# Eight adjacency tiles multiplied with the features as weights, in split fp32r parts, in a two-layer graph kernel on eight cores

## The chip, the cores and the metric

The kernel runs on the 8 cores of one Trainium2 chip, the same program on each with its own order of the inputs. The metric is the time of one execution in device microseconds, of the slowest core. A kernel is run several times and its time is the median.

## What is computed

Two graph layers over N = 4096 nodes with 256 features. The first has a two-step linear map (256 to 128 to 256) ahead of the product with the normalized adjacency, the second a linear map behind it.

```
h = max(layernorm(x), 0)
h = (h @ W1.T + b1) @ W2.T + b2
A = adj + eye;  r = rowsum(A) ** -0.5
x = x + (r[:, None] * A * r[None, :]) @ h          # layer 0
h = max(layernorm(x), 0)
d = rowsum(adj) ** -0.5
x = x + relu(((d[:, None] * adj * d[None, :]) @ h) @ W + b)   # layer 1
```

## The kernel before

**Tiles.** The nodes are cut into 8 groups of 512. adj[r, c] is the 512x512 block of group r and group c, laid out with c in the partitions: four slabs of 128 partitions by 512, 1 MB (a "tile" below). Each core computes all of layer 0 (every core needs all rows of x for layer 1) and its own 512 rows of layer 1, which are group 7 in its own numbering. adj passes through 18 slots in SBUF (`tiles` 0 to 12, `more_tiles` 13 to 17); 13 of the 64 tiles are loaded twice. The slots 13 to 17 lie where the buffers of layer 1 (`Yparts`, `hi`) are later.

**Layer 0.** U of a group is relu(layernorm(x)) @ W1.T, 4 x 128 rows by 128 columns, scaled with the layer norm's factor and r; columns 128 and 129 of U hold r and 1, so that a product with adj also gives the sums adj @ r and the row sums. The product with a tile is `multiply` (L730): for each 128 output rows and each of the four slabs a matmul with a 128x128 piece of the tile as weights and U (129 or 130 columns, fp32) as the moving operand: 16 matmuls, each two instructions in the trace, into the PSUM banks 4 and 5, one half of the tile each. VectorE or ScalarE takes each half out and adds it to `acc` before the next product may use the bank (`wait_bank`). The steps are named by row and column: `erow r c` and `row r c` for tiles below the diagonal, as soon as the tile is there, `col r c` for tiles on and above it, `late r` for column 7. U of group c needs all row sums of row c: VectorE adds the tiles of row c which have no product yet (`sum r c`, L495 to L499), folds them (`fold`), TensorE sums over the partitions (`deg c`), VectorE, GpSimd and VectorE compute r (`degA`, `pow0`, `d0`, L542), and `scaleU` (L553) finishes U. So U of group c comes only after row c is loaded and summed.

**Between the layers** for each group in the order 0, 2, 3, 4, 6, 1, 5, 7: `late`, `lateadd`, `turn0` (transpose of acc, 4 matmuls into bank 6), `turned` (ScalarE copies it), `proj` (times W2, banks 7 and 3), `x1`, `stats2`, `norm2`, `relu`.

**Layer 1.** `own g` (L858) multiplies the tile adj[7, g] with the new features, with the features as weights and the tile as the moving operand of 512 columns. Each of the two is split into a high fp32r part and the rest (`yhi`, `ylow`, `ohi` on ScalarE, `olo` on GpSimd, L434, or `olov` on VectorE, L609), and three of the four partial products are summed: 24 matmuls of 128x512 a tile. The rest of the tile is written over the tile in its slot.

**Order.** Nothing is scheduled at run time: every engine and the load queue (SP) follow a list written out by hand (`PE_ORDER`, `DVE_ORDER`, `ACT_ORDER`, `POOL_ORDER`, `LOAD_ORDER`), in order, and wait on semaphores. A load `t r c k` puts tile (r, c) into slot k, and SP waits first until the readers of the tile that was there are done. `x g` loads features for the first layer norm (`mean`, `relu0`, `turn`, `turned0`, `hidden`, `ucopy`), `xa g` loads them again for the end.

Of the kernel before, what the change touches and what calls it, by code (L numbers as in the profile page):

```python
# [36 lines left out]

PE_ORDER = """
turn 0, hidden 0, turn 1, hidden 1, turn 2, hidden 2, turn 3, hidden 3, turn 4, hidden 4, deg 0, turn 5  # L50
hidden 5, col 0 0, erow 1 0, turn 6, erow 3 0, erow 7 0, erow 4 0, erow 6 0, hidden 6, deg 1, erow 2 0
col 0 1, col 1 1, turn 7, erow 5 0, erow 2 1, hidden 7, erow 3 1, deg 2, erow 6 1, erow 5 1, erow 3 2, col 0 2
col 1 2, col 2 2, erow 5 2, erow 7 1, erow 4 1, deg 3, erow 6 2, erow 4 2, col 0 3, col 3 3, col 2 3, row 4 3
col 1 3, deg 4, row 5 3, col 1 4, col 3 4, col 0 4, row 5 4, col 2 4, deg 5, row 6 3, row 6 4, col 0 5
col 3 5, row 6 5, col 1 5, deg 6, row 7 3, col 4 5, col 1 6, col 6 6, row 7 4, bprep, col 3 6, row 7 5
row 7 6, col 0 6, col 5 6, col 2 6, erow 7 2, deg 7, col 5 5, col 4 4, col 2 5, late 0, col 4 6, turn0 0
late 2, proj 0, turn0 2, late 3, proj 2, turn0 3, late 4, proj 3, turn0 4, late 6, proj 4, turn0 6, late 1
own 0, proj 6, turn0 1, late 5, proj 1, late 7, turn0 5, own 2, proj 5, own 3, turn0 7, own 4, proj 7, own 6
own 1, own 5, own 7
"""  # L60
# [851 lines left out]
```

## Time and profile before

| | |
|---|---|
| time, 3 runs | 387.11 us median (386.61 to 387.85) |
| the profiled execution: its time, its span | 386.37 us, 384.8 us (slowest core, core 5) |
| spans of the 8 cores | 381.0 to 384.8 us |
| TensorE busy | 346.0 us (90%) |
| VectorE, ScalarE, GpSimd busy | 205.3 (53%), 107.0 (28%), 91.2 us (24%) |
| moved by DMA | 90.93 MB, 236 GB/s in the mean |

The profile is one execution, taken on the slowest core. Its time is the span from the first to the last instruction and some 1.5 us around it. Busy time counts an engine as busy while an instruction of it runs; matmuls overlap, so the printed duration of one is longer than its share of TensorE's time, and the distance from start to start is what a matmul costs. A line such as L735 stands for all products of the kind. The granted clock is the share of full speed (2.4 GHz) that TensorE was given.

### The profile page before, as it was taken

The numbers are of one execution on the slowest core, as the hardware profiler recorded it, in microseconds if no ns is written. First come the engines' busy times: TensorE is split into PE (matmuls) and PEld (weight loads), VectorE is DVE, ScalarE is ACT, GpSimd is POOL, SyncE is SP. The second block draws the span as 40 slices with busy tenths as digits, with TensorE's granted clock in tenths as the row PEclk, the third lists the DMA queues.
The fourth block names the chain that finished last, engine by engine and source line by source line (L and its number), as shares of the span: only waits on it lengthen the run. The fifth ranks groups of instructions, "written<-read, shape, count | busy, mean of one in ns | idle before, by whom it ended". The sixth has DMA issues, their size and how long they took to land.

```text
span 384.8 us, 7383 instructions; the slowest of 8 cores (381.0 to 384.8 us)
## 1 busy us (share of the span) xinstructions
PE 346.0 (90%) x2610; PEld 331.2 (86%) x2610; DVE 205.3 (53%) x385; ACT 107.0 (28%) x232; POOL 91.2 (24%) x98
## 2 busy tenths in 40 slices
PE   0276878999998999999999999999899999999994
...
PEclk9999996999996999999999999999999999999999
...
GB/s 184 330 338 337 342 329 352 320 336 325 339 341 348 279 295 324 339 289 297 340 345 341 361 256 142 130 111 202 181 232 207 13 208 55 58 164 2 0 0 58
DMA packets 14869, 90.93 MB, mean 236 GB/s; under 512 B 1776, under 2 KB 2800, under 8 KB 4976
## 3 DMA queue, kind: packets, MB, share of 16 engines
...
q14 instruction: 15, 0.12, 0.1%
...
## 4 chain that ended last, share of the span: by engine, by line
PE 81%; DMA 8%; DVE 4%; ACT 3%; issue 3%; SPq 1%; DVEq 0%; ACTq 0%
PE ps L735 58%; DMA tiles<-adj 5%; PE ps L873 4%; PE ps L871 4%; PE ps L872 4%; PE ps L855 4%; PE ps L772 3%; DMA more_tiles<-adj 2%; PE ps L726 2%; PE ps L812 2%; ACT hY L641 1%; DVE rsum L498 1%; PE ps L842 1%; DVE rsum L499 1%; DVE xsum L486 1%
## 5 line engine op out<-in xcount | busy, mean ns | idle before, releaser
L735 PE MATMUL ps<-U,tiles 128*128 128x129 f32 (+1 forms) x1696 | 199.4, 278 | 2.0 <-DVE acc L569 1.8
L735 PEld LDWEIGHTS ps<-U,tiles 128*128 128x128 f32 x1696 | 196.3, 194 | 2.8 <-issue 2.5
L679 ACT ACTIVATE hi<-tiles 128x1024 fp32r<-128x1024 f32 x16 | 16.6, 1051 | 155.2 <-PE ps L735 145.1
L569 DVE TENSOR_TENSOR acc<-acc,ps 128x258 f32<-128x258 f32 x56 | 23.2, 422 | 64.0 <-PE ps L735 63.8
L418 POOL TENSOR_TENSOR power<-degree,half_neg 128x4 f32<-128x4 f32 x8 | 8.1, 1008 | 152.5 <-DVE degree L519 152.5
L735 PE MATMUL ps<-U,more_tiles 128*128 128x129 f32 (+1 forms) x352 | 41.1, 275 | 0.0
L735 PEld LDWEIGHTS ps<-U,more_tiles 128*128 128x128 f32 x352 | 40.2, 191 | 0.2
L726 PE MATMUL ps<-ident,hY 128*128 128x128 f32 x64 | 12.8, 368 | 24.3 <-ACT hY L641 21.4
L726 PEld LDWEIGHTS ps<-ident,hY 128*128 128x128 f32 x64 | 10.5, 193 | 25.4 <-issue 25.4
L772 PE MATMUL ps<-W1s,turned 128*128 128x128 f32 x128 | 26.4, 391 | 5.4 <-ACT turned L654 5.4
L772 PEld LDWEIGHTS ps<-W1s,turned 128*128 128x128 f32 x128 | 24.7, 296 | 7.4 <-issue 7.4
L498 DVE TENSOR_TENSOR rsum<-rsum,tiles 128x1024 f32<-128x1024 f32 x19 | 23.2, 1222 | 6.8 <-DMA tiles<-adj 6.2
L871 PE MATMUL ps<-hi,Yparts 128*128 128x512 f32 x64 | 25.6, 400 | 0.0
L434 POOL TENSOR_TENSOR low<-tiles,hi 128x1024 fp32r<-128x1024 f32 x6 | 15.3, 2547 | 41.8 <-PE ps L735 37.1
L873 PE MATMUL ps<-low,Yparts 128*128 128x512 f32 x64 | 24.9, 390 | 0.0
L872 PE MATMUL ps<-hi,Yparts 128*128 128x512 f32 x64 | 24.9, 389 | 0.0
L499 DVE TENSOR_TENSOR rsum<-rsum,tiles 128x1024 f32<-128x1024 f32 x19 | 23.3, 1225 | 2.0
L447 POOL TENSOR_TENSOR xs<-xs,rsum 128x1024 f32<-128x1024 f32 x8 | 19.0, 2377 | 11.5 <-ACT rsum L689 11.5
L689 ACT ACTIVATE rsum<-b2s,ds 128x256 f32<-128x256 f32 x32 | 13.6, 496 | 28.7 <-POOL ds L441 28.7
L529 DVE TENSOR_TENSOR acc<-acc,ps 128x260 f32<-128x260 f32 x22 | 9.1, 423 | 17.6 <-PE ps L735 17.4
L591 DVE SCALAR_TENSOR_TENSOR xs<-ps,U,xs 128x256 f32<-128x256 f32 x32 | 13.7, 478 | 6.0 <-PE ps L855 5.5
L705 ACT ACTIVATE hY<-xs,ln_bias,ln_scale 128x256 f32<-128x256 f32 x32 | 16.5, 587 | 0.0
...
## 6 DMA issues: line engine op xcount, KB each, us to landing
...
```

The costliest lines, as they stand in the source:

```text
L447: nc.gpsimd.tensor_tensor(xs[:, i % X_RING], xs[:, i % X_RING], bias2, ALU.add).then_inc(x_b2, 1)
L498: then(nc.vector.tensor_tensor(rsum[:, :, :], rsum[:, :, :], tile[:, 0:2], ALU.add))
L499: last = nc.vector.tensor_tensor(rsum[:, :, :], rsum[:, :, :], tile[:, 2:4], ALU.add)
L569: nc.vector.tensor_tensor(acc[:, at, 0:COL_ONE], acc[:, at, 0:COL_ONE], ps[:, 4 + half, 0:2 * UW].rearrange("p (b n) -> p b n", b=2)[:, :, ...
L679: nc.scalar.activation(hi[:, place], half_tile(stay[0], half)[0], ACT.Copy).then_inc(hi_ok, 1)
L705: last = nc.scalar.activation(hY[:, i % 2, b], xs[:, i % X_RING, b], ACT.Relu, bias=ln_bias[:, i % 2, b:b + 1], scale=ln_scale[:, i % 2, b ...
L726: last = nc.tensor.transpose(ps[:, bank, at:at + P], src[:, 2 * half + b, f * P:(f + 1) * P], ident[:, :])
L735: last = nc.tensor.matmul(ps[:, bank, b * UW + cols.start:b * UW + cols.stop], tile[:, j, at:at + P], operand(j), start=opens and b == 0 a ...
L772: last = nc.tensor.matmul(ps[:, BANK_H, b * HID:(b + 1) * HID], turned[:, b // 2, at:at + P], W1s[:, f], start=f == 0, stop=f == KF - 1)
L871: nc.tensor.matmul(ps[:, f, :], Yhi, high[:, j], start=first, stop=False)
L872: nc.tensor.matmul(ps[:, f, :], Ylo, high[:, j], start=False, stop=False)
L873: last = nc.tensor.matmul(ps[:, f, :], Yhi, low_half[:, j], start=False, stop=final)
```

## The change

- The tiles (0, c) and (1, c) with c = 3 to 6, eight tiles above the diagonal, are no longer multiplied by `col`. A new TensorE step `split r c` takes U of group c as the weights and the tile as the moving operand of 512 columns, both split in fp32r parts, and sums three of the four partial products: 12 matmuls of 128x512 a tile. The results of the four splits of a row stay in one PSUM bank, 6 for row 0 and 7 for row 1, transposed compared with `acc`.
- `uhi c` (ScalarE) and `ulo c` (VectorE) make the parts of U; `shi r c` (ScalarE) and `slo r c` (GpSimd) those of the tile, a half each, the low part over the tile in its slot. (`slov`, the same on VectorE, is written but stands in no list.)
- `smul r c` (VectorE) sums the four slabs of the tile weighted with r into `weighted`, four passes of 128x512, because the product with column 128 (r) is missing from a split; `late 0` and `late 1` get four more matmuls of two columns with `weighted` as weights.
- `hold r` (ScalarE) copies the bank out after the last split of a row, and for groups 0 and 1 `turned` moves to VectorE and adds the held sum.
- Memory: the parts of U and of the tile use the places of `xs`, `hY` and `turned`, so SP's `xa`, ScalarE's `relu` and others get waits for the splits; `b2s` moves onto `W1s`, so the late weights wait for the last hidden.
- All five orders are new. On the load queue the tiles of row 0 come first, and x 5, x 6 and x 7 much later; 75 tile loads in place of 77. On TensorE `deg 0` stands after turn 1, and turn and hidden 7 after `deg 3`.

```diff
 PE_ORDER = """
...
+turn 0, hidden 0, turn 1, deg 0, hidden 1, col 0 0, erow 1 0, erow 3 0, erow 7 0, erow 6 0, turn 2, hidden 2
+turn 3, deg 1, erow 4 0, col 0 1, hidden 3, erow 2 0, col 1 1, erow 2 1, turn 4, erow 5 0, erow 3 1, hidden 4
+erow 6 1, deg 2, erow 5 1, erow 3 2, col 0 2, turn 5, col 1 2, hidden 5, col 2 2, turn 6, erow 5 2, hidden 6
+erow 4 1, erow 7 1, deg 3, erow 6 2, turn 7, erow 4 2, hidden 7, col 3 3, split 0 3, col 2 3, row 4 3, split 1 3
+deg 4, row 5 3, col 3 4, col 2 4, row 5 4, row 6 4, split 0 4, deg 5, row 6 3, col 3 5, row 6 5, split 1 4
+deg 6, col 4 5, row 7 6, row 7 5, col 6 6, row 7 3, col 3 6, col 2 6, split 0 5, col 5 6, row 7 4, erow 7 2
+split 1 5, col 5 5, deg 7, col 4 4, split 0 6, col 4 6, col 2 5, late 0, split 1 6, late 2, bprep, turn0 0
...
 DVE_ORDER = """
...
+mean 7, degA 3, eadd 6 2, d0 3, scaleU 3, smul 0 3, eadd 4 2, d1 3, ulo 3, sum 4 7, add 3 3, smul 1 3, sum 4 5
+sum 4 6, sum 4 4, fold 4, add 2 3, degA 4, d0 4, scaleU 4, smul 0 4, add 3 4, d1 4, ulo 4, sum 5 7, radd 4
+smul 1 4, sum 5 6, sum 5 5, fold 5, add 2 4, degA 5, radd 5, d0 5, scaleU 5, d1 5, sum 6 7, sum 6 6, fold 6
+add 3 5, ulo 5, degA 6, d0 6, scaleU 6, radd 6, smul 0 5, add 4 5, add 6 6, smul 1 6, add 3 6, add 2 6, sum 7 7
+smul 1 5, fold 7, add 5 6, smul 0 6, ulo 6, eadd 7 2, d1 6, add 5 5, degA 7, radd 7, d0 7, add 4 4, scaleU 7
...
 POOL_ORDER = """
...
+norm 4, pow1 3, pow0 3, loop 3, slo 0 3, slo 1 3, pow0 4, pow1 4, slo 0 4, norm 5, pow0 5, pow1 5, loop 4
+norm 6, loop 5, slo 1 4, pow0 6, loop 6, slo 0 5, pow1 6, slo 1 5, norm 7, slo 0 6, pow0 7, slo 1 6, olo 0 1
...
 LOAD_ORDER = """
...
+x 1, weights, x 0, t 0 1 1, t 0 5 12, t 0 4 11, t 0 0 5, t 1 5 10, t 0 6 15, t 0 3 13, t 0 7 9, t 0 2 8, t 4 0 4
+x 2, t 3 0 7, t 1 0 6, t 1 1 3, t 1 2 0, t 7 0 2, x 3, t 1 7 12, t 1 6 16, x 4, t 6 0 9, t 1 3 5, t 1 4 6
+t 2 3 10, t 2 1 12, t 2 6 7, t 2 0 2, t 5 0 9, t 2 7 4, t 2 4 1, t 2 2 2, t 3 1 4, t 6 1 3, t 2 5 12, t 5 1 9
...
+xa 2, t 4 7 8, more, t 7 0 9, t 0 7 7, xa 0, t 7 5 10, xa 3, t 1 7 5, t 2 7 0, t 3 7 12, t 7 1 7, t 5 7 0, xa 4
...
+SPLIT_BANK = {0: 6, 1: 7}
+FIRST_SPLIT = 3
...
+                if kind == "slo":
+                    r, c = step[1:]
+                    pool.wait_ge(weighted_ok, 4 * nth["smul", r, c])
+                    for half in range(2):
+                        tile, low_half = half_tile(last_stay(r, c)[0], half)
+                        pool.wait_ge(tile_hi_ok, 2 * nth["shi", r, c] + half - 1)
+                        nc.gpsimd.tensor_tensor(low_half, tile, tile_hi[:, half].bitcast(F32), ALU.subtract
+                                                ).then_inc(tile_lo_ok, 1)
...
+                if kind == "smul":
...
+                    for q in range(QB):
+                        if step == weighted_of[r][0] and q == 0:
+                            last = nc.vector.tensor_scalar(weighted[:, r], slot(stay[0])[:, q], d0_of(c, q), None, ALU.mult)
+                        else:
+                            dve.wait_ge(weighted_ok, 4 * (nth[step] - 1) + q)
+                            last = nc.vector.scalar_tensor_tensor(out=weighted[:, r], in0=slot(stay[0])[:, q],
+                                                                  scalar=d0_of(c, q), in1=weighted[:, r],
+                                                                  op0=ALU.mult, op1=ALU.add)
+                        last.then_inc(weighted_ok, 1)
...
+                if kind == "split":
+                    r, c = step[1:]
+                    pe.wait_ge(Ulo_ok, nth["ulo", c])
...
+                    for half in range(2):
+                        wait_tile_low(pe, r, c, half)
+                        low_half = half_tile(last_stay(r, c)[0], half)[1]
+                        for j in range(2):
+                            nb = 2 * half + j
...
+                            Uhi, Ulo = parts_of(c)[:, 0, nb], parts_of(c)[:, 1, nb]
+                            nc.tensor.matmul(ps[:, SPLIT_BANK[r], :], Uhi, tile_hi[:, half, j], start=first, stop=False)
+                            nc.tensor.matmul(ps[:, SPLIT_BANK[r], :], Ulo, tile_hi[:, half, j], start=False, stop=False)
+                            last = nc.tensor.matmul(ps[:, SPLIT_BANK[r], :], Uhi, low_half[:, j], start=False, stop=final)
+                        last.then_inc(unit_ps, 1)
```

## Rows read from the trace of the kernel before

**Rows 1.** The profile's page: the span, and the span in 40 equal slices.

```profile
span 384.8 us, 7383 instructions; the slowest of 8 cores (381.0 to 384.8 us)
...
PE   0276878999998999999999999999899999999994
...
PEclk9999996999996999999999999999999999999999
...
GB/s 184 330 338 337 342 329 352 320 336 325 339 341 348 279 295 324 339 289 297 340 345 341 361 256 142 130 111 202 181 232 207 13 208 55 58 164 2 0 0 58
```

**Rows 2.** TensorE timeline, 117 to 290 us: start, duration (us), line, operation, count.

```profile
117.13 1.43 PE L812 MATMUL ps<-pick_one,folded 128*128 128x2 f32 x8 [2.17 <-DVE folded L505]
...
154.08 0.95 PE L812 MATMUL ps<-pick_one,folded 128*128 128x2 f32 x8
...
165.71 14.46 PE L735 MATMUL ps<-U,tiles 128*128 128x129 f32 x128
180.01 0.95 PE L812 MATMUL ps<-pick_one,folded 128*128 128x2 f32 x8
...
275.59 14.54 PE L735 MATMUL ps<-U,tiles 128*128 128x129 f32 x128 [1.82 <-DVE acc L569]
```

**Rows 3.** Timeline of VectorE, first 116 us: waits for transfers.

```profile
61.27 1.22 DVE L486 TENSOR_REDUCE xsum<-xs 128x4 f32<-128x1024 f32 x1 [1.17 <-DMA xs<-x]
...
113.46 1.22 DVE L498 TENSOR_TENSOR rsum<-rsum,tiles 128x1024 f32<-128x1024 f32 x1 [2.45 <-DMA tiles<-adj]
114.79 1.23 DVE L499 TENSOR_TENSOR rsum<-rsum,tiles 128x1024 f32<-128x1024 f32 x1
```

**Rows 4.** Stretches: busy PE, PEld, DVE, ACT, POOL; granted clock, DMA share, GB/s.

```profile
120.00:125.00 5.00, 5.00 (x28) 5.00 (x27) 0.42 (x1) 0.00 (x0) 1.45 (x2) 0.56 1.02 346
125.00:130.00 5.00, 5.00 (x47) 5.00 (x46) 2.88 (x8) 0.00 (x0) 2.50 (x3) 1.00 0.93 275
```

**Rows 5.** The chain of waits, in order of time: start, duration (us), what.

```profile
72.38 0.87 PE ps L726 x8
...
87.58 1.78 PE ps L772 x16
89.37 0.79 PE ps L812 x8
```

**Rows 6.** Timeline of TensorE at the end: products with fp32r parts.

```profile
360.34 0.39 PE L871 MATMUL ps<-hi,Yparts 128*128 128x512 f32 x1
...
361.02 0.39 PE L871 MATMUL ps<-hi,Yparts 128*128 128x512 f32 x1
...
375.75 0.39 PE L873 MATMUL ps<-low,Yparts 128*128 128x512 f32 x1
```

**Rows 7.** Groups by line and form: busy time, mean ns of one.

```profile
L498 DVE TENSOR_TENSOR rsum<-rsum,tiles 128x1024 f32<-128x1024 f32 x19 | 23.2, 1222 | 6.8 <-DMA tiles<-adj 6.2
...
L679 ACT ACTIVATE hi<-tiles 128x1024 fp32r<-128x1024 f32 x16 | 16.6, 1051 | 155.2 <-PE ps L735 145.1 <-PE ps L873 10.1
...
L434 POOL TENSOR_TENSOR low<-tiles,hi 128x1024 fp32r<-128x1024 f32 x6 | 15.3, 2547 | 41.8 <-PE ps L735 37.1 <-ACT hi L679 4.6
...
L505 DVE TENSOR_TENSOR folded<-rsum 128x512 f32<-128x512 f32 x8 | 5.5, 691 | 0.9 <-DVE rsum L499 0.7
```

**Rows 8.** Timeline of VectorE beside the next group's.

```profile
182.97 0.17 DVE L542 SCALAR_TENSOR_TENSOR U<-degree,power 128x4 f32<-128x4 f32 x1 [0.46 <-POOL power L418]
...
227.85 1.18 DVE L542 SCALAR_TENSOR_TENSOR U<-degree,power 128x4 f32<-128x4 f32 x1 [0.46 <-POOL power L418]
...
363.37 1.22 DVE L609 TENSOR_TENSOR low<-tiles,hi 128x1024 fp32r<-128x1024 f32 x1
```

**Rows 9.** Timeline of GpSimd in the same two stretches.

```profile
227.71 1.29 POOL L425 TENSOR_TENSOR acc<-acc,U 128x520 f32<-128x520 f32 x1
...
363.91 2.94 POOL L434 TENSOR_TENSOR low<-tiles,hi 128x1024 fp32r<-128x1024 f32 x1 [3.12 <-ACT hi L679]
```

More of the change, by code:

```diff
@@ L49 @@
 PE_ORDER = """
[L50 to L54, printed above, removed]
```

179 lines of the change are left out of this document (130 added, 49 removed).

## The prediction

> **What bounds the kernel now.** I read the page first: TensorE is busy nine tenths in nearly every slice from the seventh on, and transfers run at about 340 GB/s up to the 23rd slice, so both are near their limit for the first 60% of the span and TensorE alone after it [rows 1]. Then the timeline of TensorE: its steps follow one another without a gap from the seventh slice on, except at `deg 2` (2.17 us, released by VectorE's `fold 2`) and at `col 4 4` (1.82 us) [rows 2]. `fold 2` was late because the last new tile of row 2, `t 2 5`, landed at 113.46 [rows 3]. After that idle the granted clock was 0.56 up to 125, near the lower of the two levels (1.2 of 2.4 GHz), with 28 matmul records in 5 us where the next 5 us hold 47 [rows 4]. So the first third is set by transfers, the rest by the sum of TensorE's steps. VectorE and GpSimd are far from full; they matter only where TensorE waits for them.
>
> **Durations.** Four tile steps take 180.01 - 165.71 = 14.30 us, so one fp32 step is 3.58 us [rows 2]. In the products with split parts three matmuls of 512 columns take 361.02 - 360.34 = 0.68 us, 0.227 us each [rows 6]; their printed 390 ns overlap. A warm turn takes 0.87 us, a hidden 1.78, a deg 0.79 [rows 5].
>
> **Part 1, up to `deg 3`.** Moved: the row 0 tiles and `deg 0` come first, x 5, x 6 and x 7 and their steps come later. From the two landings in [rows 3] and the bytes ahead of them in the list (18.5 MB for x 6, 35.8 MB for `t 2 5`) a transfer lands about 7 us (later 8) after its bytes at 340 GB/s. In the new list `t 6 0` has 21.6 MB up to its end: 63.6 + 6.9 = 70.4 us. TensorE gets `col 0 0` some 17 us earlier than now, but then runs out of tiles and waits for this one; that early start is worth nothing by itself. From `erow 6 0` to `deg 2` lie 9 tile steps, three turns, three hiddens and `deg 1`: 41.1 us. I add 2.4 for a low clock after the idle (bounds 0 and 3.9: the present kernel loses 3.9 in all between `deg 2` and `deg 3`, below) and 1.7 for the two hand-overs turn, ScalarE, hidden without a tile step in between: `deg 2` at about 115.7. The other condition, `t 2 5` with 35.3 MB instead of 35.8, lands 1.5 us earlier than 113.46 and with one tile's sums and the fold (3.7 us, as 113.46 to 117.13 now) gives 115.7 too. There is then hardly an idle before `deg 2`. From there to `deg 3`: 0.8 + 8 x 3.58 + 5.3 (turns and hiddens 5 and 6) = 34.7, `deg 3` at 150.4. Now the stretch holds 9 tile steps, 33.0 us of work, and takes 154.08 - 117.13 = 37.0; the 3.9 are the low clock. Part 1: 150.4 - 154.08 = -3.7 us.
>
> **Part 2, TensorE's own work from `deg 3` on.** Eight `col` steps become `split` steps: 12 x 0.227 = 2.72 instead of 3.58, 8 x -0.86 = -6.9. Four more matmuls with two columns in `late 0` and `late 1` each: nearest row is a deg, 0.8 each, +1.6 (bounds 0.4 and 2.4). Turn 7 and hidden 7 now lie behind `deg 3`: +2.65. The idle at `col 4 4` [rows 2] goes, since `deg 7` and `add 5 5` are farther apart: -1.8. bprep only moves. Part 2: -4.5. The Trainium skill (TensorE: Matmul & The Clock Gate, Back-to-back issue gap) gives a sustained 131 ns for 512 columns and 81 ns for 128; by that a split saves about 1.0 us instead of 0.86 and the eight 1.3 us more. The rows here show 227 and 112 ns and decide.
>
> **Part 3, what feeds the splits.** Per tile VectorE does `smul`: four passes of 128x512. Nearest is the 128x512 tensor_tensor, 0.69 [rows 7], with 0.1 between dependent ones (114.79 - 113.46 - 1.22) [rows 3]: 3.2 us, 25 for eight (bounds 2.0 each, if the first is quicker, and 3.6). `ulo` adds 4 x 0.69, the eight `add` steps fall away. ScalarE: sixteen `shi` halves of 1.05, with room. GpSimd: sixteen `slo` halves of 2.35 to 2.55 [rows 7]. By totals all of it is hidden. But VectorE and GpSimd stop each other: `L542`, 0.17 us elsewhere, took 1.18 us at 227.85 and ended with GpSimd's `L425` (227.71 + 1.29); `L434` at 363.91 took 2.94 instead of 2.35, as long as VectorE's `L609` (363.37 + 1.22) still ran [rows 8, 9]. Whether a waiting GpSimd half starts in the 0.1 us gap between two sums or after all of them no row shows; where TensorE needs both, the sum of the two durations is the same. The Trainium skill (SBUF — State Buffer, Who interferes with whom) says that a VectorE instruction with two SBUF inputs and a reading GpSimd one exclude each other for the whole instruction, by order of start; the trace agrees, and this rule speaks against the change. `sum`, `ulo` and `smul` (but for one pass a row) have two SBUF inputs.
>
> Walked from `deg 3` at 150.4. mean 7 stands ahead of `degA 3`, `pow1 3` ahead of `pow0 3`: U of group 3 at 156.4. `smul 0 3`, with `loop 3` (1.3) in between, ends at 160.1, `slo 0 3` at 165.0; `ulo 3` comes behind it, 165.7, where `split 0 3` was due at 164.8: 0.9 us. Then `sum 4 7`, `add 3 3` (167.8), `smul 1 3` (171.1). Now three tile sums (8.0), `fold 4` (0.7) and the two halves of `slo 1 3` (4.7) exclude each other, and `split 1 3` and `deg 4` need them all: 171.1 + 13.4 = 184.5. `deg 4` was due at 150.4 + 26.9 = 177.3 or so. Stall so far: 7.0. Without the exclusion it would be 0.6.
>
> From `deg 4` to `deg 5` TensorE needs 21.4 us. VectorE: U of group 4 after 4.2 (`L542` comes 182.97 - 180.01 = 3.0 behind the start of `deg 4` [rows 2, 8], then 1.2 more), `smul 0 4` to 7.4, `slo 0 4` to 12.2 with `ulo 4` behind it 13.0, `sum 5 7`, `radd 4`, `smul 1 4` to 18.3, two sums and fold to 24.4: a stall of 3.0. At `split 1 4` the halves of `slo 1 4` wait for `loop 4`, `loop 5` and the sums of row 6: 2.5 (bounds 0 and 4). Later `slo` steps stand beside column steps only and I price them at nothing; VectorE's one-input adds from PSUM hide them, and the price is 2.4 a half if a sum or `smul` falls beside it. After the idle of some 5 us at `deg 4` the clock falls as in [rows 4]; what that costs (3 us) is inside the wait at `deg 5`.
>
> New waits with nobody late: xa 3 waits for `split 1 5`, and `t 1 7`, `t 2 7`, `t 3 7` are queued behind it on SP; they are issued by 275 or so, 8 us or more before their late steps. bprep and turn0 0 wait for `hold`, done 1.4 us earlier. `own 2` now follows `own 0` at once and needs `olo 2 1` on GpSimd, which I find ready some 2 us early: 0, at worst 2.
>
> **Sum.** -3.7 - 4.5 + 7.0 + 3.0 + 2.5 = +4.3 us on the profiled execution: span 384.8 [rows 1], its time 386.37, so 390.7. That execution is 0.74 under the median 387.11; on the median I expect 391.4.
>
> **Rivals.** (1) *Faster: VectorE and GpSimd do not stop each other in the sums* (GpSimd finds time between them, or each sum goes on): stalls of 0.6 in place of 12.5, -7.6 us, 379.5. For it: in the present kernel no sum is ever longer than its 1.23 us; against: sums have no large GpSimd operation beside them there, and [rows 8, 9] show both directions. Chance 0.28, 377 to 383. (2) *Half*: the walk is right but smul's first pass is short and halves of `slo` fall into VectorE's waits for column steps, so that deg 4 is 3 us late and `deg 5` on time: 383 to 388.5, chance 0.20. (3) *Worse*: the low clock. TensorE idles twice before 70 us and at `deg 4`; if each costs the full 3.9 and the end chain (`olo 2 1`) comes 2 late, 395 to 400; it decides if the clock is at the lower level for over 5 us after 70 us. Chance 0.08. (4) *It doesn't do what it says*: if a matmul in a split took its printed 0.39 us, a split would take 4.7 us and the change would cost 9 us on TensorE; [rows 6] rule that out for the same shape, chance 0.02, within (3).
>
> **Chances.** Forecast 0.42 (388 to 395). A run of this kernel can tell about 0.3%, 1.2 us, from no change. Faster: (1) and 0.07 of (2), 0.35. Same, 385.9 to 388.3: 0.11 of (2), 0.12. Slower: 0.53. The range 380 to 396 leaves out the lower part of (1) and (3). The forecast's own range is 388 to 395.
>
> **What would show it.** Right: `slo` rows on GpSimd (subtraction of `tile_hi`) of more than 2.4 us, or sums on VectorE of 2 to 3.6 us, beside each other; TensorE idle before the second split and `deg 4` of about 6 us, released by `fold` or GpSimd's low; `deg 3` at 150. Wrong: sums at 1.22 while a `slo` runs, and `deg 4` near 178, then rival 1; `deg 3` at 154 or later, then part 1; three split matmuls taking other than 0.68 us, then part 2.

## The result, and the profile after

The changed kernel takes 403.9 us at the median (402.4 to 413.6), the kernel before, run beside it on the same chip, 386.9 (384.3 to 388.0): ratio 1.0446, 95% interval 1.0418 to 1.0475. Some executions of any kernel here fall into a slower state of the chip, as the one of 413.6 did, and every ratio in this text is taken from the others. The direction was right, the size was not: +4.3 us was forecast, and the profiled executions show a span of 402.3 against 384.8, +17.5.

The page of the changed kernel: the span, then busy times, then the span in 40 slices.

```profile
span 402.3 us, 7241 instructions; the slowest of 8 cores (398.6 to 402.3 us)
...
PE 338.5 (84%) x2466; PEld 317.2 (79%) x2466; DVE 249.0 (62%) x407; ACT 124.8 (31%) x252; POOL 137.1 (34%) x114
...
PE   0520578799999999994998799999999999897995
...
POOL 1100120013005001651534834066416695757320
PEclk9999998969999999997899999999999999998999
DMA  6999999986999998889169672599453120210001
```

Against [rows 1], TensorE has a hole at the 19th slice (`deg 4`) and weaker slices at the 22nd and 23rd (before `deg 6`) and near the end. TensorE's digits fill the middle and hide small idles, so the next view is its timeline, the rows that begin a `deg` step (`L927`) or follow an idle.

```profile
119.38 1.02 PE L927 MATMUL ps<-pick_one,folded 128*128 128x2 f32 x8 [0.79 <-DVE folded L542]
...
155.16 0.95 PE L927 MATMUL ps<-pick_one,folded 128*128 128x2 f32 x8
...
182.99 0.47 PE L885 MATMUL ps<-tile_hi,Uparts 128*128 128x512 f32 x1 [1.17 <-POOL low L471]
188.92 1.84 PE L927 MATMUL ps<-pick_one,folded 128*128 128x2 f32 x8 [4.31 <-DVE folded L542]
214.14 1.02 PE L927 MATMUL ps<-pick_one,folded 128*128 128x2 f32 x8 [1.28 <-DVE folded L542]
227.03 0.47 PE L885 MATMUL ps<-tile_hi,Uparts 128*128 128x512 f32 x1 [0.84 <-POOL low L471]
229.82 0.47 PE L885 MATMUL ps<-tile_hi,Uparts 128*128 128x512 f32 x1 [1.18 <-POOL low L471]
231.28 0.95 PE L927 MATMUL ps<-pick_one,folded 128*128 128x2 f32 x8
```

`deg 3` at 155.16 answers to 154.08 in [rows 2]; to `deg 4` it takes 33.8 us instead of 25.9, and the releasers alternate between VectorE's `folded` and GpSimd's `low`. Beside each other, VectorE (`L532`, `L535`, `L536`: the sums) and GpSimd (`L471`: the low part of a split tile, two halves in a row):

```profile
169.16 3.40 DVE L532 TENSOR_TENSOR rsum<-tiles 128x1024 f32<-128x1024 f32 x1
...
176.10 1.22 DVE L535 TENSOR_TENSOR rsum<-rsum,tiles 128x1024 f32<-128x1024 f32 x1
177.42 3.19 DVE L536 TENSOR_TENSOR rsum<-rsum,tiles 128x1024 f32<-128x1024 f32 x1
180.72 3.21 DVE L535 TENSOR_TENSOR rsum<-rsum,more_tiles 128x1024 f32<-128x1024 f32 x1
184.03 1.23 DVE L536 TENSOR_TENSOR rsum<-rsum,more_tiles 128x1024 f32<-128x1024 f32 x1
```

```profile
166.26 5.21 POOL L471 TENSOR_TENSOR more_low<-more_tiles,tile_hi 128x1024 fp32r<-128x1024 f32 x2 [2.48 <-DVE weighted L655]
176.39 6.45 POOL L471 TENSOR_TENSOR low<-tiles,tile_hi 128x1024 fp32r<-128x1024 f32 x2 [4.92 <-DVE weighted L655]
```

A sum takes 1.22 us, or 3.2 to 3.4 where a GpSimd half of about 2.35 gets in ahead of it; GpSimd's two halves take 6.45 where 4.7 is their own time. Three sums of this stretch are stretched (and two later ones, at 200.74 and 222.56). The adds from PSUM, with one SBUF input, are not. Two of them behind `deg 4`, each beside GpSimd's halves of `slo 0 4`:

```profile
197.83 0.42 DVE L606 TENSOR_TENSOR acc<-acc,ps 128x258 f32<-128x258 f32 x1 [0.19 <-PE ps L826]
...
199.62 0.42 DVE L606 TENSOR_TENSOR acc<-acc,ps 128x258 f32<-128x258 f32 x1 [1.36 <-PE ps L826]
...
197.85 5.18 POOL L471 TENSOR_TENSOR low<-tiles,tile_hi 128x1024 fp32r<-128x1024 f32 x2 [4.20 <-DVE weighted L655]
```

The end is the third place. TensorE, from the first `turn0` to the last products (single matmul rows and the steps between are left out):

```profile
341.52 0.47 PE L989 MATMUL ps<-hi,Yparts 128*128 128x512 f32 x1 [0.32 <-POOL low L463]
...
351.52 0.47 PE L989 MATMUL ps<-hi,Yparts 128*128 128x512 f32 x1 [1.26 <-DVE low L679]
...
367.74 3.53 PE L973 MATMUL ps<-W2s,turned 128*128 128x256 f32 x8 [2.85 <-ACT turned L786]
...
388.27 0.47 PE L989 MATMUL ps<-hi,Yparts 128*128 128x512 f32 x1 [0.63 <-DVE Yparts L639]
...
395.22 3.69 PE L999 MATMUL ps<-Wl1s,turned 128*128 128x256 f32 x16 [1.22 <-DVE turned L683]
```

The kernel before has no idle in this stretch but the last 1.22. What makes the 2.85, seen on the queues of ScalarE and GpSimd:

```profile
363.33 1.71 ACT L759 ACTIVATE rsum<-b2s,ds 128x256 f32<-128x256 f32 x4 [4.93 <-POOL xs L484]
364.95 2.06 ACT L796 ACTIVATE hY<-xs,ln_bias,ln_scale 128x256 f32<-128x256 f32 x4
366.91 0.58 ACT L786 ACTIVATE turned<-ps 128x512 f32<-128x512 f32 x1
```

```profile
356.56 2.01 POOL L492 TENSOR_TENSOR rstd<-var_eps,half_neg 128x4 f32<-128x4 f32 x1 [6.27 <-DVE var_eps L516]
358.71 0.84 POOL L493 TENSOR_TENSOR ln_scale<-rstd,d 128x4 f32<-128x4 f32 x1
359.69 0.99 POOL L494 TENSOR_TENSOR ln_bias<-mean_neg,ln_scale 128x4 f32<-128x4 f32 x1
360.64 0.20 POOL L478 TENSOR_TENSOR ds<-acc,U 128x4 f32<-128x4 f32 x1
360.80 2.39 POOL L484 TENSOR_TENSOR xs<-xs,rsum 128x1024 f32<-128x1024 f32 x1
```

`turned 7` (366.91) stands behind `b2a 7` (363.33), which waits for `b2 5` (360.80), which stands behind `norm2 1` (356.56) and `ds 7`.

One core's trace is a poor ruler here: at `deg 3` the eight cores lie between 150.2 and 154.1 us before and 150.7 and 155.2 after. This table has the median over the eight cores of each stretch, from the starts of the steps in every core's timeline of TensorE (`t0` is `turn0 0`, `fin` the last products); the lines below it are the experiments that follow. `ratio` is to the kernel before on the same chip.

| kernel | deg 3 at | 3 to 4 | 4 to 5 | 5 to 6 | 6 to 7 | 7 to t0 | t0 to fin | ratio |
|---|---|---|---|---|---|---|---|---|
| before | 152.7 | 25.9 | 22.5 | 22.4 | 44.2 | 20.8 | 87.4 | 1 |
| changed | 152.3 | 34.1 | 25.3 | 17.7 | 45.9 | 25.6 | 92.4 | 1.0446 |
| e1 | 152.5 | 27.7 | 21.9 | 14.6 | 45.9 | 25.6 | 92.4 | 1.0106 |
| e2 | 152.3 | 34.4 | 33.3 | 17.2 | 45.9 | 25.6 | 92.1 | 1.0643 |
| e3 | 153.1 | 28.9 | 22.6 | 15.5 | 49.7 | 26.4 | 89.7 | 1.0271 |
| e4 | 154.2 | 33.8 | 25.4 | 17.5 | 45.9 | 25.6 | 92.4 | 1.0479 |
| e5 | 151.9 | 33.8 | 29.2 | 17.6 | 45.9 | 25.6 | 92.4 | 1.0516 |
| e7 | 152.5 | 31.0 | 24.7 | 17.7 | 46.0 | 25.6 | 92.0 | 1.0342 |
| e8 | 151.9 | 33.8 | 29.2 | 17.4 | 52.1 | 28.6 | 90.2 | 1.0818 |
| e9 | 152.6 | 28.9 | 22.6 | 15.5 | 48.3 | 25.6 | 91.1 | 1.0235 |
| e10 | 151.4 | 33.8 | 25.4 | 17.5 | 45.9 | 25.6 | 89.2 | 1.0342 |
| e11 | 152.0 | 28.8 | 22.6 | 15.5 | 46.0 | 25.6 | 87.9 | 1.0077 |
| e12 | 152.6 | 25.9 | 22.5 | 22.4 | 46.8 | 20.7 | 88.6 | 1.0171 |
| e14 | 155.8 | 26.2 | 22.5 | 22.4 | 46.8 | 17.3 | 88.6 | 1.0004 |
| e15 | 158.1 | 33.8 | 25.4 | 17.7 | 45.9 | 25.6 | 90.9 | 1.0541 |
| e16 | 153.6 | 25.9 | 22.5 | 22.4 | 46.8 | 17.3 | 88.6 | 1.0045 |
| e17 | 152.1 | 25.9 | 22.5 | 22.4 | 44.1 | 17.3 | 88.6 | 0.9935 |

After less before, from these medians: -0.4 by `deg 3`, +6.2 from `deg 3` to `deg 6`, +6.5 to `turn0 0`, +5.0 in the end. Work also moved across these lines, so a stretch is best read against an experiment with the same order.

### The profile page after: what moved, and what is told of

It is laid out like the page before. It is cut to its first block, busy times and chain, and to the rows that moved or that the text cites. A ratio compares the mean times of both kernels' runs of the same rounds, so it can differ in the third digit from the quotient of the medians.

```text
span 402.3 us, 7241 instructions; the slowest of 8 cores (398.6 to 402.3 us)
## 1 busy us (share of the span) xinstructions
PE 338.5 (84%) x2466; PEld 317.2 (79%) x2466; DVE 249.0 (62%) x407; ACT 124.8 (31%) x252; POOL 137.1 (34%) x114
## 4 chain that ended last, share of the span: by engine, by line
PE 43%; DVE 20%; DMA 16%; issue 9%; POOL 7%; ACT 2%; SPq 1%; DVEq 1%; POOLq 0%; ACTq 0%
PE ps L826 31%; DMA tiles<-adj 11%; DMA more_tiles<-adj 5%; DVE rsum L535 5%; DVE rsum L536 4%; PE ps L973 3%; PE ps L927 2%; DVE weighted L655 2%; DVE Yparts L639 2%; POOL low L471 2%; POOL rstd L492 1%; DVE stats L508 1%; PE ps L868 1%; POOL xs L484 1%; PE ps L885 1%
## 5 line engine op out<-in xcount | busy, mean ns | idle before, releaser
L826 PE MATMUL ps<-U,tiles 128*128 128x130 f32 (+1 forms) x1696 | 201.1, 279 | 4.4 <-ACT acc L740 2.1
L606 DVE TENSOR_TENSOR acc<-acc,ps 128x258 f32<-128x258 f32 x40 | 16.3, 420 | 41.9 <-PE ps L826 41.8
L535 DVE TENSOR_TENSOR rsum<-rsum,tiles 128x1024 f32<-128x1024 f32 x23 | 28.1, 1223 | 11.7 <-DMA tiles<-adj 10.7
L927 PE MATMUL ps<-pick_one,folded 128*128 128x2 f32 x64 | 10.4, 284 | 28.2 <-DVE folded L542 28.2
L927 PEld LDWEIGHTS ps<-pick_one,folded 128*128 128x128 f32 x64 | 10.3, 242 | 29.8 <-issue 29.7
L536 DVE TENSOR_TENSOR rsum<-rsum,tiles 128x1024 f32<-128x1024 f32 x23 | 31.0, 1349 | 2.4
L711 ACT ACTIVATE hY<-xs,mean 128x256 f32<-128x256 f32 x32 | 13.6, 497 | 59.1 <-DVE mean L524 59.1
L471 POOL TENSOR_TENSOR more_low<-more_tiles,tile_hi 128x1024 fp32r<-128x1024 f32 x8 | 19.9, 2509 | 26.8 <-DVE weighted L655 21.2
L989 PE MATMUL ps<-hi,Yparts 128*128 128x512 f32 x64 | 25.6, 400 | 2.2 <-DVE low L679 1.3
L471 POOL TENSOR_TENSOR low<-tiles,tile_hi 128x1024 fp32r<-128x1024 f32 x8 | 22.4, 2819 | 11.6 <-DVE weighted L655 11.6
L749 ACT ACTIVATE hi<-tiles 128x1024 fp32r<-128x1024 f32 x16 | 16.7, 1050 | 20.8 <-PE ps L887 13.4
L776 ACT ACTIVATE tile_hi<-more_tiles 128x1024 fp32r<-128x1024 f32 x8 | 8.2, 1054 | 42.8 <-DMA more_tiles<-adj 22.9
L868 PE MATMUL ps<-W1s,turned 128*128 128x128 f32 x128 | 19.3, 314 | 1.7 <-ACT turned L724 1.7
L463 POOL TENSOR_TENSOR low<-tiles,hi 128x1024 fp32r<-128x1024 f32 x6 | 15.3, 2558 | 15.5 <-ACT hi L749 15.5
```

The costliest lines, as they stand in the source:

```text
L471: nc.gpsimd.tensor_tensor(low_half, tile, tile_hi[:, half].bitcast(F32), ALU.subtract).then_inc(tile_lo_ok, 1)
L535: then(nc.vector.tensor_tensor(rsum[:, :, :], rsum[:, :, :], tile[:, 0:2], ALU.add))
L536: last = nc.vector.tensor_tensor(rsum[:, :, :], rsum[:, :, :], tile[:, 2:4], ALU.add)
L749: nc.scalar.activation(hi[:, place], half_tile(stay[0], half)[0], ACT.Copy).then_inc(hi_ok, 1)
L826: last = nc.tensor.matmul(ps[:, bank, b * UW + cols.start:b * UW + cols.stop], tile[:, j, at:at + P], operand(j), start=opens and b == 0 a ...
L868: last = nc.tensor.matmul(ps[:, BANK_H, b * HID:(b + 1) * HID], turned[:, b // 2, at:at + P], W1s[:, f], start=f == 0, stop=f == KF - 1)
```

## The experiments

Against the changed kernel's 1.0446, one hundredth of the ratio is 3.9 us. Intervals are 0.002 to 0.005 either way.

**e1, GpSimd's work taken away.**

```diff
-nc.gpsimd.tensor_tensor(low_half, tile, tile_hi[:, half].bitcast(F32), ALU.subtract
+nc.gpsimd.tensor_tensor(low_half[:, :, 0:32], tile[:, :, 0:32],
+                        tile_hi[:, half, :, 0:32].bitcast(F32), ALU.subtract
...
-nc.tensor.matmul(ps[:, SPLIT_BANK[r], :], Uhi, low_half[:, j], start=False, stop=final)
+nc.tensor.matmul(ps[:, SPLIT_BANK[r], :], Uhi, tile_hi[:, half, j], start=False, stop=final)
```

> The changed kernel with GpSimd's subtraction of the split tiles cut to 32 of 512 columns; the third matmul of a split reads the high part again (same shape), so the low part is left out of the product. Everything else stands. Theory (VectorE's operations with two SBUF inputs and GpSimd's subtraction stop each other): deg 3 to deg 4 falls from 33.8 us to 27 to 28, deg 4 to deg 5 from 25.2 to 21.4 to 22, deg 5 to deg 6 from 17.1 to 14.3, no sum over 1.3 us in this stretch; about 13 us faster than the changed kernel, 390 to 392. Rival (VectorE's own added work, smul and ulo, makes fold late): deg 3 to deg 4 stays over 31 us, and the whole gains under 4 us.

Measured 1.0106 (1.0073 to 1.0138), 13.2 us faster. The kernel leaves the low part of the tile out of the product. VectorE does the same work as in the changed kernel, and `deg 3` to `deg 6` falls from 77.1 to 64.2 us (sums of the table's medians). The sums of the changed kernel's 177.42 and 180.72 are here

```profile
174.81 1.23 DVE L537 TENSOR_TENSOR rsum<-rsum,tiles 128x1024 f32<-128x1024 f32 x1
176.14 1.23 DVE L536 TENSOR_TENSOR rsum<-rsum,more_tiles 128x1024 f32<-128x1024 f32 x1
```

So the stall of the middle is 77.1 - 64.2 = 12.9 us, and it is GpSimd's subtraction, not VectorE's own added work. e1 takes away GpSimd's own 4.7 us a tile together with what they do to VectorE; for `deg 4` the changed kernel's rows tell the two apart. There TensorE waits for VectorE's fold (4.31 us), VectorE's queue has no idle of more than 0.17 us from 165.97 to that fold, and four of its operations in between are longer than alone: `d1 3` by 1.8 us and three sums by 2.2, 2.0 and 2.0. The end's 92.4 does not move: that is another cause.

**e2, the subtraction of four tiles on VectorE.**

```diff
-smul 0 3, eadd 4 2, d1 3, ulo 3, sum 4 7, add 3 3, smul 1 3, sum 4 5
+smul 0 3, slov 0 3, eadd 4 2, d1 3, ulo 3, sum 4 7, add 3 3, smul 1 3, slov 1 3, sum 4 5
...
-smul 0 4, add 3 4, d1 4, ulo 4, sum 5 7, radd 4, smul 1 4, sum 5 6
+smul 0 4, slov 0 4, add 3 4, d1 4, ulo 4, sum 5 7, radd 4, smul 1 4, slov 1 4, sum 5 6
```

> The changed kernel with the subtraction of the first four split tiles (0 3, 1 3, 0 4, 1 4) on VectorE, right behind the tile's smul, instead of on GpSimd. Theory (exclusion): what GpSimd did in 2.35 to 2.5 us a half VectorE does in 1.22 and nothing is stretched; TensorE needs both anyway, so deg 4 comes about 4 us earlier (stall 3 instead of 6.9), deg 5 and split 1 4 lose most of theirs: 8 to 10 us faster than the changed kernel, 393 to 396. Rival (VectorE is what is full): 4 x 2.4 = 9.8 us more on VectorE ahead of the folds make deg 4 up to 5 us later and the whole 3 to 8 us slower, 405 to 410.

Measured 1.0643, 7.6 us slower, as the rival has it, but not for its reason. Two halves take 2.36 us on VectorE, as expected. VectorE's row of the fourth:

```profile
214.02 2.58 DVE L665 TENSOR_TENSOR low<-tiles,tile_hi 128x1024 fp32r<-128x1024 f32 x2 [7.73 <-ACT tile_hi L776]
```

`slov 1 4` waits for a high part that ScalarE may make only when TensorE has done `split 0 4`; the sums of row 5 stand behind it, and TensorE waits 8.6 us at `deg 5`. `slov 0 3` in the same way held `eadd 4 2` (3.1 us at `col 3 3`). The mechanism held and the placing was wrong; e7 mends it.

**e7, the same, placed behind what TensorE waits for, and only three tiles** (against e2; `slo 1 4` is GpSimd's again).

```diff
-smul 0 3, slov 0 3, eadd 4 2
+smul 0 3, eadd 4 2, slov 0 3
...
-smul 0 4, slov 0 4, add 3 4
+smul 0 4, add 3 4, slov 0 4
...
-smul 1 4, slov 1 4, sum 5 6
+smul 1 4, sum 5 6
```

> As e2, mended: VectorE subtracts for 0 3, 1 3 and 0 4 only, behind eadd 4 2 and add 3 4, so that no add that TensorE waits for stands behind it; slo 1 4, whose high part waits for split 0 4, stays on GpSimd. Theory (exclusion, and in e2 the place in VectorE's queue spoiled it: 3.1 us at col 3 3, 7.7 us of VectorE idle in front of slov 1 4): deg 3 to deg 4 at 30 to 31.5 us instead of 33.8, deg 4 to deg 5 at 23 to 24 instead of 25.2; 3 to 6 us faster than the changed kernel. Rival (work moved to VectorE costs there what it saves, whatever its place): within 1.5 us of the changed kernel or slower.

Measured 1.0342, 4.0 us faster than the changed kernel: `deg 3` to `deg 4` 31.0, `deg 4` to `deg 5` 24.7.

**e3, all splits back to column steps; e9, only the four early ones.**

In e3 no `smul`, `ulo`, `uhi`, `shi`, `slo` or `hold` is left in any order, and each `add` stands ahead of the next step that needs its bank. A piece of TensorE's order:

```diff
-col 3 3, split 0 3, col 2 3, row 4 3, split 1 3
+col 3 3, col 0 3, col 2 3, row 4 3, col 1 3
```

> The changed kernel's orders, loads, slots and early start, with the eight splits put back to plain column steps at the same places (smul, ulo, uhi, shi, slo, hold gone, the adds back on VectorE, turned 0 and 1 on ScalarE). TensorE's own work grows by 8 x 0.83 less the 1.5 of the folded matmuls, 5.2 us; the stalls before deg 4, deg 5 and split 1 4 (13.6) go. Theory (the loss comes from what feeds the splits): 8 us faster than the changed kernel, 394 to 396, and deg 3 to deg 4 at 28 to 29. Rival (the new orders themselves cost the time): within 3 us of the changed kernel or slower. Nothing in it touches part 1: deg 3 stays at 155.

> The changed kernel with the first four splits (0 3, 1 3, 0 4, 1 4) put back to plain column steps and the last four kept. Theory (all the stall is made by the four early ones, which stand beside the sums; the late four are free): deg 3 to deg 4 at 30.3 at most (four matmul steps longer: 28.6 of work), deg 4 to deg 5 and deg 5 to deg 6 with under 1 us of stall: TensorE +3.3, stalls -13, so 9 to 10.5 us faster than the changed kernel, and about 3 faster than with no split at all. Rival (late slo steps cost as much): like e3, 6 to 7.5 us faster.

e3 1.0271, 6.8 us faster than the changed kernel; e9 1.0235, 8.2 faster, a little short of its 9 to 10.5 (1.4 us of idle at `col 4 5`, where `add 1 4` stood behind `degA 6`). With not one split left, the new orders are still 10.5 us slower than the kernel before. That had no place in my prediction, which put the whole loss on what feeds the splits.

**e4 and e5, part 1.** e4 moves one step, e5 changes slot numbers alone.

```diff
-erow 7 0, erow 6 0, turn 2, hidden 2, turn 3, deg 1, erow 4 0
+erow 7 0, erow 4 0, erow 6 0, turn 2, hidden 2, turn 3, deg 1
```

```diff
-t 2 7 4, t 2 4 1, t 2 2 2, ... t 2 5 12
+t 2 7 14, t 2 4 17, t 2 2 1, ... t 2 5 14
```

> The changed kernel with erow 4 0 ahead of erow 6 0 instead of behind deg 1; its tile landed long before. Theory (in part 1 the transfers stood still from 73.9 to 88.9 because tile t 2 7 waits for the slot that erow 4 0 reads, and the rest of row 2 came late for it): transfers go on at 72 to 74, deg 1 within 1.5 us of 80.9, deg 2 at 114 to 116.5 instead of 119.4, deg 3 at 151 to 152.5; 3 to 5 us faster than the changed kernel. Rival (the low clock behind the idle at deg 1 or transfers at their limit set it): deg 2 stays within 1 us of 119.4, and the whole within 1.2 us.

> The changed kernel with other slot numbers only: slots 14 and 17, which stand empty until loads 54 and 43 of its list, take t 2 7 and t 2 4, and the later loads take the slot that is free earliest. Theory (in part 1 the queue of loads stands still from 73.9 to 88.9 us behind a slot that TensorE's erow 4 0 still reads, and goes on at TensorE's pace after it): t 2 5 lands at about 112 instead of 115.7, deg 2 at 115.5 to 116.5, deg 3 at 151 to 152.5, and the whole is 3 to 4.5 us faster than the changed kernel. Rival (TensorE's own work with the low clock sets deg 2): within 1.2 us of it.

e4: 1.0479, no gain. `erow 4 0` had covered the time in which U of group 1 is made: without it TensorE idles 3.7 us behind `deg 1` and the clock falls. e5: 1.0516, 2.7 us slower. Its transfers are repaired; the stretch of 98 to 102 us in the windows of the changed kernel and of e5 (columns as in [rows 4]; the last is GB/s):

```profile
98.00:102.00 4.00, 4.00 (x39) 4.00 (x38) 0.89 (x3) 4.00 (x14) 0.00 (x0) 1.00 0.53 152
```

```profile
98.00:102.00 4.00, 4.00 (x38) 4.00 (x37) 2.57 (x4) 3.91 (x14) 0.00 (x0) 1.00 1.01 340
```

and yet `deg 3` comes 0.4 us earlier, not 2.7 to 4. From `deg 1` to `deg 3` e5 gains 1.4 us (70.3 against 71.7 between the medians), but its `deg 1` comes 1.0 later, for a reason that stays open. So that standstill of the transfers cost 1.4 us at most. The loss of e5 is my own later slots: TensorE waits for tiles 2.4 us at 177.2 and 4.2 at 209.5.

**e15, TensorE kept at work in its idles.**

```diff
-erow 7 0, erow 6 0, turn 2, hidden 2, turn 3, deg 1
+erow 7 0, warm 24, erow 6 0, turn 2, hidden 2, turn 3, warm 12, deg 1
```

> The changed kernel with 24 small products of the identity (128x128, into unused columns of bank 3) in TensorE's idle time ahead of erow 6 0 and 12 ahead of deg 1. Theory of the low clock (TensorE's idle before 70 and before 81 us is what brings the clock to its lower level, and its cost is in part 1's miss): erow 6 0 takes 3.8 us instead of up to 5.5, the two steps behind deg 1 7.3 instead of 9.8, deg 3 on the median core 1 to 2.5 us earlier than 152.3. Rival (the wait for the tile and the fold set it, and TensorE catches up nothing): deg 3 and the whole within 1 us of the changed kernel.

```profile
70.70 5.52 PE L911 MATMUL ps<-ident 128*128 128x128 f32 x48
...
85.43 2.84 PE L911 MATMUL ps<-ident 128*128 128x128 f32 x24
88.11 0.95 PE L927 MATMUL ps<-pick_one,folded 128*128 128x2 f32 x8
```

Measured 1.0541, slower. The filler took 8.4 us, more than the idle; `deg 1` came 5.8 us later than in the changed kernel, and `deg 3` 5.8 later too (158.1 against 152.3). From 70 us to `deg 3` nothing takes such a delay back: this stretch goes at the pace of TensorE's own steps, and what feeds it comes later with it (on five cores `deg 2` still waits 0.6 to 2.4 us for `fold 2`). The clock stayed up: the step behind the filler took 3.75, and the two steps behind `deg 1` take 7.6 us on all eight cores, where the changed kernel has 9.05 to 9.82 on four of its cores. Yet `deg 1` to `deg 2` took 35.2 us on the median core, against 35.7 in the changed kernel and 34.7 to 35.2 in the seven kernels that share its part 1 (e1, e2, e3, e7, e9, e10, e11). So on the median core the low clock costs about 0.5 us there, within the spread of these kernels, and not the up to 3.9 of my bounds.

**e8, the end's low halves made earlier.** The tiles of splits 0 6 and 1 6 in the first 13 slots, and

```diff
-shi 0 6, shi 1 6, ohi 0 1, hold 0, hold 1, b2a 0, ohi 0 0                      (ScalarE)
+shi 0 6, ohi 0 1, ohi 0 0, shi 1 6, ohi 2 0, ohi 2 1, hold 0, hold 1, b2a 0
...
-pow0 7, slo 1 6, olo 0 1, ds 0                                                 (GpSimd)
+pow0 7, olo 0 1, slo 1 6, olo 2 0, olo 2 1, ds 0
```

> As e5, and the tiles of splits 0 6 and 1 6 sit in the first 13 slots, so that the memory of the five others is free after split 1 5 instead of split 1 6; ScalarE makes ohi 0 1 and 0 0 ahead of shi 1 6 and ohi 2 0, 2 1 right behind it, GpSimd the low halves of 0 1, 2 0, 2 1 before turn0 0. Theory (the end stage loses 7 us because three of GpSimd's 2.35 us halves and the hi halves were pushed into it): from turn0 0 to the end of own 7 84 to 86 us instead of 90.9; with e5's gain 8 to 10 us faster than the changed kernel. Rival (the end's own order, b2a 7 ahead of turned 7, makes it): 90 us stay, and only e5's gain is seen.

Measured 1.0818. The whole says nothing, since the new slots make tiles and adds late (`deg 6` to `turn0 0` 80.7 instead of 71.5). In the end stretch itself the idles at 341 and 351 are gone and it takes 90.2 instead of 92.4; the wait before `proj 7` stays. Both theories had a part.

**e10, three places in the end's queues; e11, e9 with them.**

```diff
-x1 1, olov 4 0, stats2 1, ylow 6, lateadd 7   (VectorE)
+x1 1, lateadd 7, olov 4 0, stats2 1, ylow 6
-norm2 1, ds 7, b2 5                           (GpSimd)
+ds 7, b2 5, norm2 1
-b2a 7, relu 1, turned 7                       (ScalarE)
+turned 7, b2a 7, relu 1
```

> The changed kernel with three places in the end's queues changed: lateadd 7 right behind x1 1 on VectorE, ds 7 and b2 5 ahead of norm2 1 on GpSimd, turned 7 ahead of b2a 7 on ScalarE. Theory (of the 7.8 us that the end stage, turn0 0 to the last products, takes beyond its 84.6 of work, 4.3 at proj 7 are made by this queueing: ds 7 stands behind norm2 1 and lateadd 7, and turned 7 behind b2a 7 that waits for them): the idle of 2.9 before proj 7 and the low clock behind it (1.5) go, turn0 0 to the last products takes 87.5 to 88.5 instead of 92.4, 4 to 5 us faster than the changed kernel. Rival (the chain to ylow 7 is late in any case and takes the time back at own 7): 1 to 2 us faster.

> e9 (four late splits, four early ones as column steps) with e10's three moves and add 1 4 ahead of degA 6. If the parts add: e9's 1.0235 less 4 to 5 us and less the 1.4 us idle at col 4 5 gives 1.007 to 1.011 against the kernel before. Rival (they take turns at the same chain): 1.015 or more.

e10 1.0342, 4.0 us faster than the changed kernel, the end at 89.2; e11 1.0077 (1.0048 to 1.0106). The parts add, e11 within its forecast, and of the changed kernel's 17 us 14.3 are accounted for by four splits taken back and four queue places.

**e12, e14, e16, e17, late splits in the kernel before.** The kernel before keeps its start, loads and end; splits 0 5, 1 5, 0 6 and 1 6 go behind `deg 6`.

```diff
-col 0 5, col 3 5, row 6 5, col 1 5, deg 6, row 7 3, col 4 5, col 1 6, col 6 6, row 7 4, bprep, col 3 6
-row 7 5, row 7 6, col 0 6, col 5 6, col 2 6, erow 7 2, deg 7, col 5 5, col 4 4
+col 4 5, col 3 5, row 6 5, col 5 5, deg 6, row 7 3, split 0 5, col 6 6, split 1 5, row 7 4, split 1 6, col 3 6
+row 7 5, row 7 6, split 0 6, col 5 6, col 2 6, erow 7 2, deg 7, bprep, col 4 4
```

> The kernel before with its own start, loads, slots and end orders, and only the four late splits (0 5, 1 5, 0 6, 1 6) put in, all behind deg 6; col 4 5 and col 5 5 go ahead of deg 6 in their place. Here VectorE and GpSimd stand idle (8.6 and 1.8 us busy of 39 between 231 and 270 us), so smul and slo have room. Theory (a split pays what its matmuls save where both feeding engines are idle): TensorE 4 x 0.83 less 1.5 for the folded matmuls, less the 1.8 us idle at col 4 4: 3 to 4 us faster than the kernel before, ratio 0.989 to 0.993. Rival (the slo halves and the late ohi push the end stage as in the changed kernel): 1.00 to 1.015.

Measured 1.0171, the rival's side. `olo 2 1` stood ahead of `pow1 6` on GpSimd and waited for `erow 7 2`; VectorE's `degA 7` behind `d1 6` waited with it, and the adds behind that:

```profile
275.95 2.35 POOL L461 TENSOR_TENSOR low<-tiles,hi 128x1024 fp32r<-128x1024 f32 x1 [19.77 <-PE ps L824]
278.26 1.02 POOL L447 TENSOR_TENSOR power<-degree,half_neg 128x4 f32<-128x4 f32 x1
```

e14 mends this and one place in the loads:

```diff
-loop 6, slo 1 5, slo 1 6, slo 0 6, olo 2 1, pow1 6, olo 2 0, norm 7, olo 0 1, pow0 7
+pow1 6, loop 6, slo 1 5, slo 1 6, slo 0 6, norm 7, olo 0 1, pow0 7, olo 2 1, olo 2 0
...
-t 2 5 12, t 7 4 1
+t 7 4 1, t 2 5 12
```

> e12 with two queue places mended: on GpSimd pow1 6, norm 7 and pow0 7 stand ahead of olo 2 1 and olo 2 0 (in e12 olo 2 1 waited 19.8 us for erow 7 2, with pow1 6 behind it, and VectorE's d1 6 and degA 7 behind that: 3.8 us of TensorE idle at deg 7), and in the list of loads t 2 5, which waits for split 0 5, stands behind t 7 4 (1.9 us idle and 1.9 of low clock at row 7 4). Theory (the splits themselves pay here): deg 6 to deg 7 at 44 us instead of 46.7, deg 7 to turn0 0 at 16.5 to 17 instead of 20.8, the end 88.6 as in e12: 6 to 7 us faster than e12, ratio to the kernel before 0.988 to 0.994. Rival (other waits come up in their place): over 0.997.

1.0004 (0.9984 to 1.0024): `deg 7` to `turn0 0` fell to 17.3 as expected, `deg 6` to `deg 7` did not (46.8). VectorE's `smul` beside GpSimd's halves:

```profile
235.69 5.43 DVE L653 SCALAR_TENSOR_TENSOR weighted<-tiles,U,weighted 128x512 f32<-128x512 f32 x4
...
241.70 7.02 DVE L653 SCALAR_TENSOR_TENSOR weighted<-more_tiles,U,weighted 128x512 f32<-128x512 f32 x4
```

Four passes of 0.82 alone are 3.3 us. e16 sets two tile steps between the splits, e17 repairs what that did to the loads:

```diff
-split 0 5, col 6 6, split 1 5, row 7 4, split 1 6, col 3 6, row 7 5, row 7 6, split 0 6, col 5 6, col 2 6
+split 0 5, col 6 6, row 7 4, split 1 5, col 3 6, row 7 5, split 1 6, row 7 6, col 5 6, split 0 6, col 2 6
...
-shi 0 5, shi 1 5, uhi 6
+shi 0 5, uhi 6, shi 1 5
```

```diff
-t 7 4 1, t 2 5 12, t 7 6 2, more, t 5 7 8, t 7 7 6, t 7 2 3
+t 7 4 1, t 7 7 6, t 2 5 12, t 7 6 2, more, t 7 2 3, t 5 7 8
```

> e14 with the four splits farther apart (two tile steps between them where there were one or none) and uhi 6 ahead of shi 1 5 on ScalarE. In e14 smul 1 6 and 0 6 took 5.4 and 7.0 us beside GpSimd's halves instead of 2.9 to 3.3, and splits 1 5, 1 6 and their second halves waited 0.3, 0.5 and 1.2 us for GpSimd. Theory (what is left of the loss is the exclusion with too little distance between splits): no idle in front of a split, deg 6 to deg 7 at 44 to 45 us instead of 46.75, ratio to the kernel before 0.993 to 0.997. Rival (new waits in the loads behind the later splits, or the spread between cores hides it): 0.998 or more.

> e16 with t 7 7 ahead of t 2 5 and t 7 2 ahead of t 5 7 in the list of loads. In e16 no split waited, but t 7 7 stood behind t 5 7, whose slot split 1 6 now frees later: it landed at 263.5, sum 7 7 held VectorE's queue with add 5 6 behind it, and TensorE idled 3.4 us on the slow cores. Theory (with that gone the four splits' saving is left): deg 6 to deg 7 at 44.7 to 45 us on all cores instead of 44.7 to 49.4, ratio to the kernel before 0.992 to 0.996. Rival (the saving is smaller than the spread): 0.997 to 1.001.

e16 1.0045: no split waits any more, but `t 7 7` does, 3.4 us on the slow cores. e17 0.9935 (0.9913 to 0.9957), `deg 6` to `deg 7` at 44.1 on every core: 2.5 us faster than the kernel before, and the fastest kernel of this study. The exclusion is still there; with the distance TensorE no longer waits for it. Two of e17's four `smul`:

```profile
232.44 7.12 DVE L653 SCALAR_TENSOR_TENSOR weighted<-tiles,U,weighted 128x512 f32<-128x512 f32 x4
...
240.14 5.50 DVE L653 SCALAR_TENSOR_TENSOR weighted<-more_tiles,U,weighted 128x512 f32<-128x512 f32 x4
```

## Why the prediction was right in direction and wrong in size

**Part 1 (-3.7 forecast; -0.4 on the median core, +1.1 on the profiled ones): failed, for three reasons that add to 3.3.** The landing at 70.4 was right (`erow 6 0` at 70.01), and `deg 2`, forecast at 115.7, is at 116.3 on the median core (0.6). From there to `deg 3` I counted 34.7; it takes 36.0 (1.3). The third is the base: I subtracted 154.08, the slowest of eight cores, from a count made for a core without mishap; the median core before is at 152.7 (1.4). The changed kernel's slowest core loses 2.9 more. e15 shows what sets it, TensorE's own steps from 70 us on, and e5 that the transfers are worth 1.4 at most. That `deg 2` came within 0.6 is luck in part: the 2.4 for a low clock before it were not that. Behind `deg 1` three cores lose 1.5 to the low clock (35.70 from `deg 1` to `deg 2`, against 34.16 on core 4, which keeps the full clock and waits for nothing), and three others wait 1.2 to 1.5 for VectorE at full clock instead.

**Part 2 (-4.5): held.** A split was forecast at 2.72 us; no printed 390 ns counted in full, so rival 4 fell. The spacing of the changed kernel's own split matmuls:

```profile
257.33 0.48 PE L885 MATMUL ps<-tile_hi,Uparts 128*128 128x512 f32 x1
...
258.11 0.39 PE L885 MATMUL ps<-tile_hi,Uparts 128*128 128x512 f32 x1
...
258.80 0.39 PE L885 MATMUL ps<-tile_hi,Uparts 128*128 128x512 f32 x1
...
259.48 0.39 PE L885 MATMUL ps<-tile_hi,Uparts 128*128 128x512 f32 x1
...
260.17 10.90 PE L826 MATMUL ps<-U,tiles 128*128 128x129 f32 x96
```

The whole split is 260.17 - 257.33 = 2.84 us; three matmuls take 0.68 or 0.69, 0.23 each. The Trainium skill (TensorE: Matmul & The Clock Gate, Back-to-back issue gap) has a sustained 131 ns for 512 columns and an isolated gap near 216; these rows lie by the second. From `deg 3` to `deg 6` e1 takes 64.2 us where the walk had 75.1 - 12.5 = 62.6: this part is 1.6 short.

**Part 3 (+12.5): held, term by term.** With e1 as the zero, the stretches are 6.4, 3.4 and 3.1 us longer; forecast 7.0, 3.0 and 2.5, in all 12.9 against 12.5. Rival 1 (379.5) was wrong in what decides it: GpSimd does get in between two dependent sums, and the next sum is held for it. `smul` alone is 3.0 us where its first pass is the short one (0.47 to 0.49) and 3.3 where it is not, forecast 3.2. The rule of the Trainium skill (SBUF — State Buffer, Who interferes with whom) that decided this step agrees with the rows in both halves: operations with two SBUF inputs wait (3.19 instead of 1.22), the adds with one do not (0.42).

**The end (priced at 0, at worst 2): the step that failed most.** `turn0 0` to the last products has 84.6 us of work (83.1 from the steps' durations and the 1.5 for the copy of the last result, as 87.4 - 85.9 before) and takes 92.4: 7.8 lost. I looked at one new neighbour (`own 2` behind `own 0`, `olo 2 1`) and not at the three queues, whose order is new from `late 0` on. e10 shows 3.2 of it in the queueing of `lateadd 7`, `ds 7`, `b2 5`, `turned 7`, e8 2.2 in the high and low halves of `own`, which the last split pushes back (the first high half from 258.8 us to 299.2, GpSimd's first low half from 269.4 to 300.4). No run has both, so that the two add is not shown; if they do, some 2.4 are left, whose cause stays open. e3, without a split, has 0.8 less work there (one `late` step has no products with two columns) and takes 89.7: 89.7 - 83.8, 5.9 of the 7.8, is still lost, the wait ahead of `proj 7` among it:

```profile
360.38 3.19 PE L966 MATMUL ps<-W2s,turned 128*128 128x256 f32 x8 [2.92 <-ACT turned L782]
```

So most of it belongs to "all orders set anew".

**Sum.** With the prediction's durations and stalls, counted step by step, the kernel ends at 388.4 us (150.4, then 75.1 to `deg 6`, then 162.9), 0.7 under the 389.1 of its rounded sum. The profiled core is at 402.3: 4.8 later in part 1 (155.2), 1.0 in the middle (76.1), 8.1 from `deg 6` on (171.0), of which the end's queues are 7.8. Rival 3 (395 to 400, at 0.08) came nearest in time, with the low clock and the end chain as causes: the clock is worth about 0.5 in part 1, the end is nearly four times the 2 it was given, and the time lies above its range too.
